# Two FFNs around attention on one core: the last chunk's down products in two steps per tile

**Trace summary.** How to read it: one execution, slowest core, us unless ns; L and a number is a source line. 1 busy time by engine, 2 the same in 40 slices (tenths; PEclk the granted TensorE clock), 3 DMA queues, 4 the chain that set the end, 5 groups by cost and what they waited for, 6 DMA issues and landing times.

```text
span 816.2 us, 17340 instructions
## 1 busy us (share of the span) xinstructions
PE 785.5 (96%) x6160; PEld 529.5 (65%) x6160; DVE 618.3 (76%) x1263; ACT 547.6 (67%) x1064; POOL 389.9 (48%) x430
## 2 busy tenths in 40 slices
PE   5999999999999999999999999999999999999995
PEld 4788878767555555565554575554556447888985
DVE  5676577899898998898988888998889725555442
ACT  3765665533786877757767857777787896566542
POOL 2777768533444552263461253331232445665553
PEclk8999999999999999999999999999999999999998
DMA  9900252502463766273555454652662112010011
GB/s 307 353 2 1 78 155 78 157 1 53 123 196 99 192 186 170 73 192 117 170 120 144 107 120 140 165 122 74 186 121 57 44 41 65 16 39 27 27 39 41
DMA packets 65795, 89.78 MB, mean 110 GB/s; under 512 B 19756, under 2 KB 31404, under 8 KB 65452
## 3 DMA queue, kind: packets, MB, share of 16 engines
q1 hardware_dynamic: 65564, 88.57, 38.3%
q10 hardware_dynamic: 144, 0.07, 0.0%
HBM read 45.52 MB, written 40.76 MB: 106 GB/s over the span
## 4 chain that ended last, share of the span: by engine, by line
PE 83%; ACT 6%; DVE 4%; issue 3%; POOL 1%; DMA 1%; SPq 0%; POOLq 0%; DVEq 0%; ACTq 0%
PE psum L922 17%; PE psum L1027 16%; PE psum L1010 12%; PE psum L890 12%; PE psum L985 10%; PE psum L948 10%; ACT PT L1135 3%; PE psum L995 3%; PE psum L908 2%; DVE NP L1256 2%; PE psum L900 1%; POOL HL_f L1316 1%; DMA RD<-wd 1%; DVE HH_f L1216 1%; ACT HH_f L1099 1%
## 5 line engine op out<-in xcount | busy, mean ns | idle before, releaser
L1135 ACT ACTIVATE PT<-psum 128x512 f32<-128x512 f32 (+2 forms) x640 | 309.9, 583 | 105.7 <-PE psum L1010 103.9
L1256 DVE TENSOR_REDUCE NP<-psum 128x1 f32<-128x512 f32 (+2 forms) x448 | 261.0, 644 | 25.6 <-PE psum L995 17.2
L1367 POOL TENSOR_SCALAR_AFFINE_SELECT PT<-PT 128x512 f32<-128x512 f32 x128 | 80.2, 636 | 177.3 <-ACT PT L1135 170.8
L1010 PE MATMUL psum<-Q,K 50*128 50x512 f32 (+2 forms) x768 | 143.9, 409 | 3.4 <-ACT PT L1135 0.9
L922 PE MATMUL psum<-XH,WG_f 128*128 128x512 f32 x352 | 143.7, 408 | 2.4 <-issue 2.0
L985 PE MATMUL psum<-K,Q 48*128 48x512 f32 (+2 forms) x768 | 140.5, 392 | 3.7 <-ACT PT L1135 2.5
L1027 PE MATMUL psum<-PT,V 128*32 128x512 f32 (+3 forms) x1536 | 143.8, 492 | 0.1
L922 PE MATMUL psum<-XL,WG_f 128*128 128x512 f32 x352 | 139.4, 396 | 0.0
L1316 POOL TENSOR_TENSOR HL_f<-HF_f,HH_f 128x512 fp32r<-128x512 f32 x80 | 103.2, 1296 | 71.4 <-ACT HH_f L1099 71.4
L1010 PEld LDWEIGHTS psum<-Q,K 50*128 50x128 f32 x768 | 67.9, 184 | 76.7 <-issue 27.9
L1209 DVE SCALAR_TENSOR_TENSOR HF_f<-psum,US,G_f 128x512 f32<-128x512 f32 x90 | 67.3, 750 | 58.8 <-ACT G_f L1088 31.7
(11 more groups left out here) (83 smaller groups left out, 1053.5 us busy)
## 6 DMA issues: line engine op xcount, KB each, us to landing
zd<-ZH SPq DMA_DIRECT2D x32, 512.0 KB, 3.9
Q<-zd SPq DMA_DIRECT2D x64, 192.0 KB, 3.8
K<-zd SPq DMA_DIRECT2D x64, 192.0 KB, 4.8
zd<-ZL SPq DMA_DIRECT2D x16, 512.0 KB, 4.8
od<-OS SPq DMA_DIRECT2D x32, 256.0 KB, 3.0
OC<-od SPq DMA_DIRECT2D x32, 128.0 KB, 2.7
SC<-rd_ SPq DMA_DIRECT2D x32, 128.0 KB, 2.8
out<-X SPq DMA_DIRECT2D x16, 256.0 KB, 2.1
```

The lines of the kernel that those rows point to most:

```text
L1010: ins = tn.matmul(dst, K[k][r, p, j * P:(j + 1) * P], Q[k][r, p, 512 * c2 + base:512 * c2 + 512], start=True, stop=True)
L1135: sc.activation(dst, src, ACT.Exp, scale=0.25).then_inc(S["act_exp"], 1)
L1256: ve.tensor_reduce(out=acc, in_=src, axis=AX, op=ALU.max, negate=True).then_inc(S["dve_max"], 1)
L1367: gp_.affine_select(out=pt, in_=pt, compare_op=ALU.is_ge, fill=0.0, base=0, pattern=[[0, 4], [1, P]], channel_multiplier=-1).then_inc(S["p ...
```

**Timings so far.**

| | before |
|---|---|
| time, median of 3 runs (lowest to highest) | 816.71 us (815.28 to 823.77) |
| the profiled execution: its own time, its span | 817.89 us, 816.2 us |
| PE (TensorE matmul) busy | 785.5 us, 96% |
| DVE (VectorE) busy | 618.3 us, 76% |
| ACT (ScalarE) busy | 547.6 us, 67% |
| POOL (GpSimd) busy | 389.9 us, 48% |
| chain that ended last: PE, ACT, DVE, issue | 83%, 6%, 4%, 3% |

**Computes.**

```python
# x: (4, 1024, 256) float32; INTER = 704; the weights of both FFNs are the same
x = x + 0.5 * ffn(layernorm(x))
x = x + attention(layernorm(x))      # 16 heads, causal, rotary
x = x + 0.5 * ffn(layernorm(x))      # "FFN 2" below

def ffn(x):
    g = (x @ gate_w.T) * gate_s      # gate_w, up_w, down_w hold -1, 0, 1
    u = (x @ up_w.T) * up_s
    return ((silu(g) * u) @ down_w.T) * down_s
```

**Change tried.** For chunk 7 of FFN 2 alone, the down product of each tile is made in two pieces. `pe_da` takes blocks 0 to 3 (8 matmuls) and becomes ready when those have `HH` and `HL`; `pe_dn` takes the last two blocks (3 matmuls) and adds to the same bank. Each of the four tiles has a bank of its own. VectorE scales each tile by itself (256 columns), GpSimd adds tiles 0 and 1 to `X`, VectorE adds tiles 2 and 3, and each tile has its own store of 128 KB. The list `PASSES` states the order of the passes over rows that a sort by key gave before. The number of matmuls is the same.

```diff
+def by_tile(ph, c):
+
+    return (ph, c) == (2, 7)
...
+DOWN_FIRST = 4
...
+        for pr, tt in ((pr, tt) for pr in range(2) for tt in range(2) if by_tile(ph, c)):
+            key = at + PACE["down"][0] + PACE["down"][1] + pr + 0.5 * tt
+            add(key - 3, 960, "pe_da", ph, c, pr, tt, after=last[:2 * DOWN_FIRST] + w, room=(1,))
+            add(key, 360, "pe_dn", ph, c, pr, tt, after=last + [("pe_da", ph, c, pr, tt)], room=("with", ("pe_da", ph, c, pr, tt)))
...
+            add(key + 2, dve_ns(256) + 100, "dve_t2", ph, c, pr, tt, after=[("pe_dn", ph, c, pr, tt), ("pool_x",) + t2],
+                empties=[("pe_da", ph, c, pr, tt)])
+            add(key + 2, dve_ns(256) if pr else pool_ns(256), "dve_xe" if pr else "pool_x", ph, c, pr, tt, after=[("dve_t2", ph, c, pr, tt)])
+            add(key + 2, 600, "dma_out", c, pr, tt, after=[("dve_xe" if pr else "pool_x", ph, c, pr, tt)], size=1.3e5)
         for pr in range(2):
+            if by_tile(ph, c):
+                continue
...
-                elif kind == "pe_dn":
+                elif kind in ("pe_da", "pe_dn"):
                     ph, c, pr, tt = a
-                    if tt == 0:
+                    split = by_tile(ph, c)
+                    some = range(NI) if not split else range(DOWN_FIRST) if kind == "pe_da" else range(DOWN_FIRST, NI)
+                    if kind == "pe_da" if split else tt == 0:
                         take(piece)
-                    dst, rows = bank(*piece)[:, tt * D:(tt + 1) * D], slice((2 * pr + tt) * P, (2 * pr + tt + 1) * P)
+                    off = 0 if split else tt * D
+                    dst, rows = bank(*piece)[:, off:off + D], slice((2 * pr + tt) * P, (2 * pr + tt + 1) * P)
                     terms = []
-                    for i in range(NI):
+                    for i in some:
...
+                elif kind == "dve_t2" and len(a) == 4:
...
+                    ve.scalar_tensor_tensor(T2[ph][slot[f"T2f{ph}", a[:3]]][:, cols], bank("pe_da", *a)[:, 0:D], 0.5,
+                                            DS[:, :], ALU.mult, ALU.mult).then_inc(S["dve_t2"], 1)
+                elif kind == "dve_xe":
...
+                    ve.tensor_tensor(X[:, t, :], X[:, t, :], T2[ph][slot[f"T2f{ph}", a[:3]]][:, tt * D:(tt + 1) * D], ALU.add).then_inc(S["dve_xe"], 1)
...
+                elif kind == "pool_x" and len(a) == 4:
...
+                    gp_.tensor_tensor(X[:, t, :], X[:, t, :], T2[ph][slot[f"T2f{ph}", a[:3]]][:, tt * D:(tt + 1) * D], ALU.add).then_inc(S["pool_x"], 1)
...
+                elif name == "out" and len(a) == 3:
+                    c, pr, tt = a
+                    t = 4 * c + 2 * pr + tt
+                    e.wait_ge("dve_xe" if pr else "pool_x", 2, c, pr, tt)
+                    sy.dma_start(xdst[:, t:t + 1, :], X[:, t:t + 1, :]).then_inc(sem, 16)
```

More of the change, by code:

```diff
@@ L337 @@
         "column block": 2.308, "down": (15.503, 6.708)}
+PASSES = ([("f1", c) for c in range(4)] + [("a", 0), ("f1", 4), ("f1", 5), ("a", 1), ("f1", 6), ("f1", 7)] + [("a", c) for c in range(2, 2 * B)]
+          + [("f2", c) for c in range(8)])
 def x_ready(who, c):
@@ L476, in ffn @@
         w = [("pe_branch",)] if ph == 1 else [("dma_w2",)]
+        for pr, tt in ((pr, tt) for pr in range(2) for tt in range(2) if by_tile(ph, c)):
+            key = at + PACE["down"][0] + PACE["down"][1] + pr + 0.5 * tt
+            add(key - 3, 960, "pe_da", ph, c, pr, tt, after=last[:2 * DOWN_FIRST] + w, room=(1,))
+            add(key, 360, "pe_dn", ph, c, pr, tt, after=last + [("pe_da", ph, c, pr, tt)], room=("with", ("pe_da", ph, c, pr, tt)))
+            p.ring("T2" + who, 2, (ph, c, pr)) if tt == 0 else None
+            t2 = p.prior["T2" + who, (ph, c, pr)]
+            add(key + 2, dve_ns(256) + 100, "dve_t2", ph, c, pr, tt, after=[("pe_dn", ph, c, pr, tt), ("pool_x",) + t2],
+                empties=[("pe_da", ph, c, pr, tt)])
+            add(key + 2, dve_ns(256) if pr else pool_ns(256), "dve_xe" if pr else "pool_x", ph, c, pr, tt, after=[("dve_t2", ph, c, pr, tt)])
+            add(key + 2, 600, "dma_out", c, pr, tt, after=[("dve_xe" if pr else "pool_x", ph, c, pr, tt)], size=1.3e5)
         for pr in range(2):
+            if by_tile(ph, c):
+                continue
             key = at + PACE["down"][0] + PACE["down"][1] * pr
@@ L621, in timetable, with pass_of @@
     weights()
[L623 to L635, removed]
+    def pass_of(who, c):
+        if who == "a":
+            b, cc = divmod(c, 2)
+            a, z = PACE["first q, k, v"][2 * cc:2 * cc + 2]
+            if b:
+                a = A[NG * (b - 1)] + G * (PACE["q, k, v"][0] + PACE["q, k, v"][1] * cc)
+                z = a + PACE["q, k, v"][2] * G
+            qkv(b, cc, a, z)
+        elif who == "f1":
+            x_pass(who, c, f1[c] - (PACE["rows ahead"] if c else 20))
+        else:
+            x_pass(who, c, f2[c] - (EARLY if c < 2 else PACE["rows ahead"] + 1))
+    for who, c in PASSES:
+        pass_of(who, c)
     for c in range(8):
@@ L947, in tensor_program @@
                         h, w = part[:, rows], WD[ph][:, i, :]
-                        ins = tn.matmul(dst, f32(h) if general else h, f32(w) if general else w, start=(n == 0), stop=(n == len(terms) - 1))
-                    ins.then_inc(S["pe_dn"], 1)
+                        ins = tn.matmul(dst, f32(h) if general else h, f32(w) if general else w, start=(n == 0 and some[0] == 0),
+                                        stop=(n == len(terms) - 1 and some[-1] == NI - 1))
+                    ins.then_inc(S[kind], 1)
                 elif kind == "pe_qk":
@@ L1216, in vector_program @@
                     ve.tensor_tensor(HH[ph][s][0:64, :], HF[ph][slot[f"Gf{ph}", a]][ul, :], f32(HH[ph][s][ul, :]), ALU.subtract).then_inc(S["dve_hl"], 1)
+                elif kind == "dve_t2" and len(a) == 4:
+                    ph, c, pr, tt = a
+                    e.wait_ge("pe_dn", *a)
+                    e.wait_ge("dma_ds")
+                    e.wait_ge("pool_x", *prior[f"T2f{ph}", a[:3]])
+                    cols = slice(tt * D, (tt + 1) * D)
+                    ve.scalar_tensor_tensor(T2[ph][slot[f"T2f{ph}", a[:3]]][:, cols], bank("pe_da", *a)[:, 0:D], 0.5,
+                                            DS[:, :], ALU.mult, ALU.mult).then_inc(S["dve_t2"], 1)
+                elif kind == "dve_xe":
+                    ph, c, pr, tt = a
+                    t = 4 * c + 2 * pr + tt
+                    e.wait_ge("dve_t2", *a)
+                    e.wait_ge("act_xn", f"f{ph}", c, 2 * pr + tt)
+                    ve.tensor_tensor(X[:, t, :], X[:, t, :], T2[ph][slot[f"T2f{ph}", a[:3]]][:, tt * D:(tt + 1) * D], ALU.add).then_inc(S["dve_xe"], 1)
                 elif kind == "dve_t2":
```

**Forecast.** Only the tail after about 799 us was to change: TensorE's last down products, scaling, adds and last store in sequence. 4.8 us (earlier products) + 0.6 (adds) less 0.2 (stores) gave 5.2 us: 811.5 us, range 809.5 to 814.0.

**Effect.** Run time went down by 0.6%.

| | before | after |
|---|---|---|
| median of 20 runs each (lowest to highest) | 816.83 us (813.8 to 823.77) | 812.12 us (810.98 to 818.3) |
| ratio after to before | | 0.994, 95% interval 0.992 to 0.996 |
| profiled execution: time, span | 817.89 us, 816.2 us | 813.68 us, 812.0 us |
| granted clock over the profiled span | 0.99 | 0.99 |

The kernel became 0.6% faster: 4.7 us between the medians, and 3.3 to 6.5 us by the interval (0.004 and 0.008 of 816.8). The profiled spans differ by 816.2 - 812.0 = 4.2 us. The two traces reach the low part of block 3 within 0.03 us of each other (799.01 and 798.98), so nearly all of the 4.2 us lies in the tail. That these two executions arrive together is chance: at 163 us the one after was 1.46 us ahead.

The account below looks back on a forecast made before the run.

Parts of the forecast that it names:

- The main cause: At the tail, the 32 down matmuls of blocks 0 to 3 need only block 3's low part, ready at 800.29 us.
- The start and the order: First down products start near 800.4 us, end at 804.2; the last part is ready at 803.34, so 12 follow without wait.
- The feared way to a slower kernel: First step ahead of remaining gate and up products: TensorE waits for `HL`, clock falls, VectorE queues; end near 818 us.
- milder miss: Low clock for all 32 first down products, 6.8 us instead of 3.8, giving about 814 us.
- The products' end: TensorE's last down products end at 805.6 us instead of near 810.45, 4.8 us earlier.
- A granted clock of 0.52 after the wait of 2.63 us: Before, the low clock lasts about 3.5 us of the down products; after, with hardly any wait, it should stay high.
- The stretch behind the products: Scaling and adds by halves end about 1.4 us after the products, at 807.0, gaining 0.6; then 3.7 us nearly unchanged.
- The four stores: At the span's end, four stores close together cost 0.2 us of the gain.

**Why the prediction was right, and which terms of it failed.**

**The main cause was as forecast: the first down products run in a wait.** TensorE used to wait for the low part of the last half block with work at hand that didn't need it. Split after block 3, the products start 0.14 us after the low part of that block instead of 3.19 us: 3.05 us of the 4.2 us between the profiled spans. That this causes the gain is shown from both sides. With the products of blocks 0 to 3 made to wait for all six blocks, and everything else by tile as in the change, the kernel took 816.98 us against 816.46 before (ratio 1.0001, interval 0.997 to 1.0031). With the two steps kept, and adds and stores by pair of tiles, it took 812.25 us (0.9946, 0.9926 to 0.9966), as much as the full change with 812.12.

**The start and the order held.** The prediction set the first down product at 800.4 us and had the last low part ready before the products of blocks 0 to 3 are through; the trace shows 800.40, and 803.31 against about 804.4. The feared way to a slower kernel, these products put ahead of gate and up products, didn't come about. Its milder miss, the low clock for all 32 first products, adds 6.8 - 3.8 = 3.0 us to the 811.5 us forecast, so it would have given 814.5 us and not "about 814"; it didn't come about either.

**The products' end was set 0.27 us too early.** It was forecast for 805.6 us and came at 805.87. 44 x 0.118 = 5.2 us counts from start to start; the last matmul's own 0.28 us comes on top, and 5.47 us was measured.

**A granted clock of 0.52 after the wait of 2.63 us was taken as fixed, and it isn't.** Of the 4.8 us forecast for an earlier end of the products, 1.5 us were clock (6.97 against 5.47 us). The lower level, 1.2 GHz, came in the first profile of the kernel before; a second profile of the same kernel, with the same wait of 2.63 us, shows 1.00, and so does the kernel in which the products of blocks 0 to 3 wait for all six blocks. With the filler matmuls taken out too, so that the wait was 3.98 us, the products began at 1.00 and the clock fell to the lower level 1.2 us later, in the one profile taken; that the longer wait was the cause isn't shown. So the change takes away a risk as well as a wait: with the clock high before, its tail was 14.38 us, 2.6 us longer than after; with the clock low, 15.91, 4.2 us longer. How often it falls in the kernel before wasn't measured; the interval of the measured gain, 3.3 to 6.5 us, holds 4.2 and not 2.6. The Trainium skill, "TensorE: Matmul & The Clock Gate", in the part on the clock gate, says of slow matmuls at a kernel's start that their number changes from run to run of one kernel; that agrees in kind with 0.52 and 1.00 behind the same wait here.

**The stretch behind the products was sized right up to the last add and wrong behind it.** The adds end 1.50 us after the products (1.4 forecast, 2.07 before). The four stores were to cost 0.2 us more; from the last add to the span's end it took 4.63 us instead of 3.68, 0.95 more, which is more than the 0.57 us that the finer adds gained. The number of stores doesn't explain it: with two of 256 KB behind the same adds, that stretch took 4.47 us (805.53 to 810.0), and with four, where the products of blocks 0 to 3 waited for all six blocks, 3.73 us. The packets of the stores show where the time lies. After, all but 24 of the 512 packets had moved by 809.10 us, 1.73 us after the last add; before, all but 16 by 814.30, 1.79 us after it. The rest came one at a time, until 811.13 and 815.30 us: 2.03 us against 0.99, about as much longer as the whole stretch. In both profiles they began when an instruction packet ended that had run since 808.80 (after) and 813.32 us (before). That this packet holds them up is argued from these times; no run tried it.

From the products' end to the span's end the three profiles with adds and stores by pair lie between 5.74 and 5.77 us and the five with adds by tile between 5.24 and 6.13 us: shorter where the products ran in one step (5.24 to 5.57), longer where they ran in two (5.97 and 6.13). So with one step, and the clock high in both, the finer cut took 0.5 us off (13.89 us from the end of the low part of block 3 to the span's end, against 14.38 before); with two steps the late packets ate it.

**The sum.** 5.2 us were forecast, 4.2 us lie between the profiled spans and 4.7 us between the medians; the time was to be 811.5 us and is 812.12. Of the 1.0 us that the profiled spans fall short, 0.75 us are the stores. That the time came so near is in part luck: the sum rests on one profile of the kernel before that happened to show the low clock. With the tail of its second profile the same working gives 2.6 us and, from the 816.71 us of the first three runs, 814.1 us, just above the range; this is an estimate from those two profiles.

**What to carry to other kernels.**

Where an engine waits at the end for the last part of a sum, look for the terms that are ready already, and let it work through them in the wait: here letting 32 of 44 products start before the last part was ready was worth the whole gain that could be measured, though no product was saved. Cutting the work behind it finer paid 0.6 us up to the last add and nothing at the end here, because the last store's landing, 3.0 to 4.1 us after its issue, varied by more than that. A low clock in one profile is one draw: look at a second profile before it goes into a sum as a constant.

**What had not been expected of the hardware.**

The granted clock after an idle stretch of TensorE of 2.63 us differed between executions of the same instructions, 0.52 in one profile and 1.00 in another, worth 1.5 us on 44 matmuls.

The last store's landing ran from 3.0 to 4.1 us without regard to its size (256 KB: 3.1 to 4.1 us, 128 KB: 3.0 to 3.9 us). In the profile after, the bulk of its bytes had moved by about 809.1 us, and few packets still came until about 811.1 us. In all eight profiles taken, two of the kernel before, one of the kernel after and five of its variants, one instruction packet of 0.02 MB was moved in the stretch of the last stores, as here after:

```profile
q1 hardware_dynamic: 463, 0.41, 26.6%
q8 instruction: 1, 0.02, 1.2%
```

These are packets, MB and share of 16 engines from 807.3 us to the end of the span. The next three lines are from 808.8 to 809.2, from 809.2 to 809.6, and from 809.2 us to the end:

```profile
q8 instruction: 1, 0.02, 14.5%
...
DMA packets 0, 0.00 MB, mean 0 GB/s; under 512 B 0, under 2 KB 0, under 8 KB 0
...
q1 hardware_dynamic: 27, 0.02, 3.5%
```

The instruction packet took 0.93 us (14.5% of 16 engines in 0.4 us), from 808.80 to 809.73. No other packet moved between 809.2 and 809.6, and from 809.72 on the stores' last 24 of 1 KB, with 3 small ones, came one at a time. In six of the eight profiles, this one among them, the last 16 to 24 packets of the stores began within 0.03 us of the end of the instruction packet, and the last of them had moved 1.0 to 1.4 us after it. No run moved or removed that packet, so that it holds the stores up is argued from this timing and isn't shown.
